# Local attention weights divided by their sums before they are turned, and outputs made already turned

**Profiler page.** The page is one execution under the profiler, slowest core; times in us unless marked ns, Lnnn a source line. Parts: engine busy times, 40 slices in busy tenths (PEclk is TensorE's granted clock), DMA queues, the critical chain, the costliest instruction groups (busy, mean ns, idle before and its releaser), DMA issues. The chain is left out here.

```text
span 2291.9 us, 48678 instructions
## 1 busy us (share of the span) xinstructions
PE 1751.4 (76%) x18176; PEld 1080.2 (47%) x18176; DVE 1396.4 (61%) x2755; ACT 1145.3 (50%) x1914; POOL 671.5 (29%) x697
## 2 busy tenths in 40 slices
PE   1789888766589898767658988975677899896774
PEld 0445445343355564435335555533445555553464
DVE  2877676375576665556655766646576576663731
ACT  1446545423367776531436776752155677663233
POOL 0434332022333323412322333341142333333202
PEclk9899999877899999977879999996788999998787
DMA  5300000032511111012341112012242111101354
GB/s 198 91 9 11 9 9 2 16 102 73 116 43 43 54 53 31 22 50 78 107 83 53 44 47 62 17 27 75 58 128 77 44 46 53 44 17 41 91 151 154
DMA packets 135002, 139.29 MB, mean 61 GB/s; under 512 B 27208, under 2 KB 118472, under 8 KB 134216
## 3 DMA queue, kind: packets, MB, share of 16 engines
q1 hardware_dynamic: 130656, 127.58, 20.3%
q0 software_dynamic: 4096, 8.40, 1.2%
HBM read 104.91 MB, written 28.90 MB: 58 GB/s over the span
## 5 line engine op out<-in xcount | busy, mean ns | idle before, releaser
L986 DVE TENSOR_REDUCE mx<-PS 128x2 f32<-128x1024 f32 (+3 forms) x384 | 361.9, 953 | 161.8 <-PE PS L790 88.2
L1134 ACT ACTIVATE P<-PS 128x1024 f32<-128x1024 f32 (+3 forms) x384 | 306.5, 811 | 240.9 <-PE PS L819 119.8
L856 PE MATMUL PS<-w_qkv,hT 128*128 128x512 f32 x384 | 205.4, 633 | 5.8 <-DVE rb L1021 4.0
L1258 POOL TENSOR_TENSOR nrm<-nrm,minus_half 128x16 f32<-128x16 f32 x64 | 195.4, 3053 | 5.3
L833 PE MATMUL PS<-P,Vst 128*9 128x512 f32 (+3 forms) x1536 | 166.4, 506 | 16.0 <-ACT P L1134 15.7
L1247 POOL COPY V_C<-V_A 64x520 f32<-64x520 f32 x56 | 36.0, 642 | 470.4 <-ACT V_A L1163 278.7
L815 PE MATMUL PS<-Qs,Ks 51*128 51x512 bf16 (+3 forms) x768 | 130.3, 341 | 52.9 <-DVE sm L1044 24.2
L790 PE MATMUL PS<-Ks,Qs 48*128 48x512 bf16 (+3 forms) x768 | 132.0, 340 | 39.7 <-DVE sm L1044 12.5
L459 ACT ACTIVATE h_exp<-PS,w_exp 128x128 f32<-128x128 f32 x368 | 104.6, 371 | 114.1 <-PE PS L419 113.5
L419 PE MATMUL PS<-xgT,w_exp 128*128 128x128 f32 x736 | 110.1, 299 | 57.4 <-DMA w_exp<-in_w_exp 56.5
L1041 DVE TENSOR_REDUCE mxl<-PS 128x4 f32<-128x512 f32 x128 | 82.4, 685 | 88.2 <-PE PS L888 87.9
(11 more groups left out here) (225 smaller groups left out, 4041.0 us busy)
## 6 DMA issues: line engine op xcount, KB each, us to landing
w_exp<-in_w_exp SPq DMA_DIRECT2D x92, 514.0 KB, 3.9
parts_dram<-parts SPq DMA_DIRECT2D x96, 128.0 KB, 2.4
xp<-xpos_dram SPq DMA_DIRECT2D x64, 128.0 KB, 2.2
Ks<-parts_dram SPq DMA_DIRECT2D x192, 32.0 KB
xg<-xg_dram SPq DMA_DIRECT2D x92, 64.0 KB, 3.2
y_dram<-y_exp SPq DMA_DIRECT2D x92, 64.0 KB, 3.6
Qs<-parts_dram SPq DMA_DIRECT2D x48, 96.0 KB
Ks<-parts_dram SPq DMA_DIRECT2D x96, 48.0 KB
```

The lines of the kernel that those rows point to most:

```text
L856: pe.matmul(bank(use, n), hT[:, 128 * i:128 * i + 128], w_qkv[:, l, INNER * third:INNER * third + INNER], start=True, stop=True).then_inc( ...
L986: dve.reduce_max(mx[:, G % 2, 2 * p:2 * p + 2, i % 4, lo // 512], two_banks(("ma", "mb"), m, hi - lo), AX.X).then_inc(S("max_read"), 1)
L1134: act.activation(P[:, n % NP, :, 0:hi - lo], two_banks(("ka", "kb"), n, hi - lo), ACT.Exp, scale=1.0 / math.sqrt(DH)).then_inc(S("exp"), 1)
L1258: pool.tensor_tensor(flat, flat, minus_half[:, 0:2 * LH], ALU.pow).then_inc(S("nrm"), 1)
```

**Old kernel.**

- median of 3 runs: 2306.3 us (2301.21 to 2308.79)
- the profiled execution: 2293.66 us, its span 2291.9 us
- TensorE busy (PE): 1751.4 us, 76%
- TensorE weight loads (PEld): 1080.2 us, 47%
- VectorE busy (DVE): 1396.4 us, 61%
- ScalarE busy (ACT): 1145.3 us, 50%
- GpSimd busy (POOL): 671.5 us, 29%
- granted TensorE clock, mean: 0.893

**Reference program.**

```python
def local_attention(q, k, v):
    ...
    bk, bv = (look_around(bk), look_around(bv))
    ...
    sim = jnp.einsum('bhwid,bhwjd->bhwij', bq, bk)
    ...
    sim = jnp.where(mask, -jnp.finfo(sim.dtype).max, sim)
    attn = jax.nn.softmax(sim, axis=-1)
    out = jnp.einsum('bhwij,bhwjd->bhwid', attn, bv)
    return out.reshape(b, h, n, d)

def _layer(x, wqkv, qs, ksc, wo, lg, lb, w1, b1, w2, b2):
    ...
    o = local_attention(q, k, v)
    o = o.transpose(0, 2, 1, 3).reshape(b, n, INNER)
    x = x + o @ wo
    ...
```

**Patch.** The exponentiated weights are summed by VectorE and divided by GpSimd while they lie token by token; then they are turned and copied as before. The product takes the values as the stationary operand (64 columns, without the column of ones) and the turned weights as the moving one, and its result has features on the partitions and tokens in the columns, in one PSUM bank for all heads. The step that turned the outputs on TensorE goes, and with it the two steps of division by VectorE; ScalarE copies the product as it is. The estimates and places in the scheduler are changed with the steps.

```diff
--- before.py
+++ after.py
@@ -570,7 +570,6 @@
                 PT = sb("PT", [128, LH, 128], F32, attn)
                 mxl = sb("mxl", [128, LH], F32, attn)
                 rd = sb("rd", [128, LH], F32, attn)
-                o_tok = sb("o_tok", [128, INNER], F32, attn)
                 oT = sb("oT", [128, 4, 128], F32, attn)
 
                 hs = sb("hs", [128, NT, D], F32, attn)
@@ -618,9 +617,8 @@
                             places += [(at + 9.0, "turn_y", j), (at + 11.0, "project_y", j), (at + 12.0, "add_y", j)]
                 for n in range(NJ):
                     for dt, step in ((-6, "tables"), (0, "k"), (0.9, "q"), (1.9, "v_tile"), (2.2, "rotate_k"), (3.3, "rotate_q"), (5.0, "squares"), (6.5, "add"),
-                                     (13.5, "turn_k"), (14.2, "turn_q"), (16.2, "scores"), (18.0, "less_max"), (21.5, "weights"),
-                                     (23.3, "turn_p1"), (24.2, "turn_p0"), (25.8, "values1"), (26.7, "values0"), (27.2, "over_sum1"),
-                                     (28.2, "over_sum0"), (30.2, "turn_o"), (32.0, "back"), (33.4, "xs")):
+                                     (13.5, "turn_k"), (14.2, "turn_q"), (16.2, "scores"), (18.0, "less_max"), (21.5, "weights"), (22.8, "sums"), (24.2, "over_sum"),
+                                     (26.3, "turn_p1"), (26.9, "turn_p0"), (28.5, "values0"), (29.7, "turn_o"), (31.0, "back"), (32.4, "xs")):
                         places.append((JOB_AT[n] + dt, step, n))
                 for f in range(NF):
                     at = JOB_AT[4 * f + 3] + 33.5
@@ -701,13 +699,13 @@
                     add("PE", "scores", n, 1.3, [("ACT", "turn_k", n), ("ACT", "turn_q", n)], uses=("s0", "s1"))
                     add("DVE", "less_max", n, 2.85, [("PE", "scores", n), n and ("PE", "turn_p0", n - 1)], frees=("s0", "s1"))
                     add("ACT", "weights", n, 1.06, [("DVE", "less_max", n)])
+                    add("DVE", "sums", n, 1.35, [("ACT", "weights", n), n and ("POOL", "over_sum", n - 1)])
+                    add("POOL", "over_sum", n, 1.95, [("DVE", "sums", n)])
                     for g in (1, 0):
-                        add("PE", f"turn_p{g}", n, 0.52, [("ACT", "weights", n), g == 0 and ("PE", "turn_p1", n)], uses=(f"p{g}",))
-                        add("ACT", f"turn_p{g}", n, 0.6, [("PE", f"turn_p{g}", n), n and ("PE", f"values{g}", n - 1)], frees=(f"p{g}",))
-                        add("PE", f"values{g}", n, 0.6, [("ACT", f"turn_p{g}", n), ("POOL", "v_tile", n), g == 0 and ("PE", "values1", n)], uses=(f"o{g}",))
-                        add("DVE", f"over_sum{g}", n, 0.65, [("PE", f"values{g}", n), n and ("PE", "turn_o", n - 1)], frees=(f"o{g}",))
-                    add("PE", "turn_o", n, 0.52, [("DVE", "over_sum1", n), ("DVE", "over_sum0", n)], uses=("to",))
-                    add("ACT", "turn_o", n, 0.6, [("PE", "turn_o", n), n and ("PE", "back", n - 1)], frees=("to",))
+                        add("PE", f"turn_p{g}", n, 0.52, [("POOL", "over_sum", n), g == 0 and ("PE", "turn_p1", n)], uses=(f"p{g}",))
+                        add("ACT", f"turn_p{g}", n, 0.6, [("PE", f"turn_p{g}", n), n and ("PE", "values0", n - 1)], frees=(f"p{g}",))
+                    add("PE", "values0", n, 1.2, [("ACT", "turn_p1", n), ("ACT", "turn_p0", n), ("POOL", "v_tile", n)], uses=("ot",))
+                    add("ACT", "turn_o", n, 0.6, [("PE", "values0", n), n and ("PE", "back", n - 1)], frees=("ot",))
                     add("PE", "back", n, 0.55, [("ACT", "turn_o", n)], uses=("bk",))
                     add("DVE", "xs", n, 0.28, [("PE", "back", n)], frees=("bk",))
                 for f in range(NF):
@@ -736,7 +734,7 @@
                 plan.run()
                 FREED = {"gx": "xgT", "ue": "e_gelu", "de": "y_exp", "cos": "rot_read", "sin": "rot_read", "v": "v_out", "ma": "max_read", "mb": "max_read", "m": "m_read", "ka": "exp", "kb": "exp",
                          "o": "y_part", "y": "yT", "py": "y_added", "k": "k_rot", "q": "q_rot", "vt": "v_a", "tk": "kT", "tq": "qT",
-                         "s0": "less_max", "s1": "less_max", "p1": "PT1", "p0": "PT0", "o1": "on1", "o0": "on0", "to": "oT", "bk": "xs",
+                         "s0": "less_max", "s1": "less_max", "p1": "PT1", "p0": "PT0", "ot": "oT", "bk": "xs",
                          "th": "hn", "ug": "gelu", "ua": "hid", "dn": "x_ffn", "hx": "hT1"}
                 bank_of = plan.bank_of
 
@@ -891,23 +889,20 @@
                             last.then_inc(S("scores"), 1)
 
                         def turn_p(g, n):
-                            pe.wait_ge(S("p"), n + 1)
+                            pe.wait_ge(S("p_over_sum"), n + 1)
                             turn(f"p{g}", n, [sm[:, 4 * g + c, :] for c in range(4)], f"p{g}_turned")
 
-                        def local_values(g, n):
-                            pe.wait_ge(S(f"PT{g}"), n + 1)
+                        def local_values(n):
+                            pe.wait_ge(S("PT1"), n + 1)
+                            pe.wait_ge(S("PT0"), n + 1)
                             pe.wait_ge(S("v_c"), n + 1)
-                            free_bank(f"o{g}", n)
+                            free_bank("ot", n)
                             for c in range(4):
                                 for w, V in ((0, V_C[:, n % 2]), (1, V_A[:, n % 3])):
-                                    last = pe.matmul(PS[64 * w:64 * w + 64, bank_of[f"o{g}", n], (LD + 1) * c:(LD + 1) * (c + 1)],
-                                                     PT[:, 4 * g + c, 64 * w:64 * w + 64], V[:, 2 * c + g, :], start=True, stop=True)
-                            last.then_inc(S(f"pv{g}"), 1)
-
-                        def turn_o(n):
-                            for g in (1, 0):
-                                pe.wait_ge(S(f"on{g}"), n + 1)
-                            turn("to", n, [o_tok[:, 128 * c:128 * c + 128] for c in range(4)], "o_turned")
+                                    for g in range(2):
+                                        last = pe.matmul(PS[LD * g:LD * g + LD, bank_of["ot", n], 128 * c + 64 * w:128 * c + 64 * w + 64],
+                                                         V[:, 2 * c + g, 0:LD], PT[:, 4 * g + c, 64 * w:64 * w + 64], start=True, stop=True)
+                            last.then_inc(S("pv0"), 1)
 
                         def back(n):
                             pe.wait_ge(S("oT"), n + 1)
@@ -946,8 +941,7 @@
                                  "k": k, "q": lambda n: project(n, "q", 0, "q_made"), "v_tile": lambda n: project(n, "vt", 2, "v_made"),
                                  "turn_k": turn_k, "turn_q": turn_q, "scores": scores,
                                  "turn_p1": lambda n: turn_p(1, n), "turn_p0": lambda n: turn_p(0, n),
-                                 "values1": lambda n: local_values(1, n), "values0": lambda n: local_values(0, n),
-                                 "turn_o": turn_o, "back": back, "turn_h": turn_h,
+                                 "values0": local_values, "back": back, "turn_h": turn_h,
                                  "up_g": lambda u: up(u, 1, "ug"), "up_a": lambda u: up(u, 0, "ua"), "down": down, "turn_x": turn_x}
                         if out_before is not None:
                             steps.update(tiles_on_tensor(pe, q, bank, free_bank))
@@ -1044,14 +1038,12 @@
                                 last = dve.tensor_tensor(sm[:, 4 * g:4 * g + 4, :], s[g], mxl[:, 4 * g:4 * g + 4].unsqueeze(2).to_broadcast([128, 4, 128]), ALU.subtract)
                             last.then_inc(S("less_max"), 1)
 
-                        def over_sum(g, n):
-                            dve.wait_ge(S(f"pv{g}"), n + 1)
+                        def sums(n):
+                            dve.wait_ge(S("p"), n + 1)
                             if n:
-                                dve.wait_ge(S("o_turned"), n)
-                            o = bank(f"o{g}", n, 0, 4 * (LD + 1)).rearrange("p (k s) -> p k s", k=4)
-                            link(dve.reciprocal(rd[:, 4 * g:4 * g + 4], o[:, :, LD]))
-                            dve.tensor_tensor(o_tok[:].rearrange("p (k g d) -> p k g d", k=4, g=2)[:, :, g, :], o[:, :, 0:LD],
-                                              rd[:, 4 * g:4 * g + 4].unsqueeze(2).to_broadcast([128, 4, LD]), ALU.mult).then_inc(S(f"on{g}"), 1)
+                                dve.wait_ge(S("p_over_sum"), n)
+                            link(dve.reduce_sum(rd[:], sm[:], AX.X))
+                            dve.reciprocal(rd[:], rd[:]).then_inc(S("rd"), 1)
 
                         def xs(n):
                             dve.wait_ge(S("back"), n + 1)
@@ -1099,7 +1091,7 @@
                         steps = {"rotate": rotate, "split": split, "maxima": maxima, "turn_max": minus_max, "normalise": normalise, "add_y": add_y,
                                  "rotate_k": lambda n: rotate_local(n, "k", 1, "sq_k", "k_rot"), "rotate_q": lambda n: rotate_local(n, "q", 0, "sq_q", "q_rot"),
```

(15 more changed lines are left out.)

**Predicted.** TensorE was taken as the engine others nearly always wait for in layer 0's mixed phase. From 2306 us, 27 us of removed turns came off and 5 us went back for later block ends: 2284 us, range 2256 to 2310.

**Effect.** The kernel now needs 1.8% more time.

| | before | after |
|---|---|---|
| median | 2307.3 us (2301.21 to 2308.79, 4 runs) | 2343.73 us (2338.52 to 2347.32, 4 runs) |
| ratio to before, 95% interval | | 1.0176 (1.0142 to 1.0211) |
| span of the profiled execution | 2291.9 us | 2336.8 us |
| granted TensorE clock, mean | 0.893 | 0.866 |

The change made the kernel slower by 1.8%, where 1% faster was forecast. The traced execution of before (2293.66 us) was 13.6 us faster than its median and that of after (2338.52 us) 5.2 us faster, so the two traces differ by 44.9 us and the medians by 36.4.

What follows compares the result with a forecast made beforehand.

Steps and rivals of the forecast that it cites:

- both with room: Mixed phase of layer 0: VectorE gains 11 to 12 us of work and GpSimd 124, both with room for it.
- The gain of 27 us from TensorE: Layer 0: of 40.2 us of removed output turns, about two thirds come off the span; TensorE's bubbles absorb the rest.
- The longer path of a tile: From weights to output, near 3 us more a tile, showing only at 16 block ends; 5 us given back.
- its rival: 16 block ends each show 3 us and GpSimd's queue delays norms: 48 us against 27, 2327 us; slower had chance 0.17.
- The rival's other half: GpSimd's in-order queue holds up the next tile's norms; part of the rival's 48 us; slower had chance 0.17.

Runs made afterwards that it cites:

- both steps short: Kernel after, same lists and waits, sums replaced by a maximum over 8 of 128 columns and division cut to 1 column: 2314.96 us, ratio 1.0060.
- the product alone: Kernel after without the sums and the division, outputs undivided, order planned anew: 2309.85 us, ratio 1.0034.

**Why the prediction was wrong.**

2284 us was forecast and 2343.73 measured. Of the difference, 27 us were to come off TensorE and didn't, and two new steps that were counted as free cost about 33.

**The main cause.** The slowdown comes from the two steps that the change adds for every tile, VectorE's sums and GpSimd's division: without them the kernel took 2309.85 us (1.0034 of before), with them 2343.73 us (1.0176). About half of the loss is a collision: GpSimd's long product over 128x1024 holds up VectorE's instructions that run beside it. With ten powers per partition in its place, which held GpSimd just as long (1.97 us against 1.90) but moved hardly any data, the kernel took 2322.66 us (1.0084, interval 1.0055 to 1.0113, against 1.0142 to 1.0211 with the division), about 21 us less. With the division cut to one column of 128 it took 2330.39 us (1.0102, an interval that overlaps that of 1.0084), so GpSimd's time itself costs nothing that these runs resolve. The trace has room for the 21 us: ten normalisations beside the division took 1.7 us more each and three additions of expert outputs 1.45 us more. The rest is in part VectorE's sums (cut short as well: 1.0102 to 1.0060, about 10 us, with overlapping intervals). The last 0.6% stays with both steps short; with neither step it was 1.0034 (0.9996 to 1.0073). No run divides it between the stops in the lists, the new order and the product.

This split holds for the lists of after. With both steps added to the kernel before, nothing taken away, the kernel took 2376.11 us (1.0347), while normalisations and additions there grew by only 8 us; VectorE was busy 88.9 us more. Why the steps cost that much there is open.

**The term that decided: "both with room".** The prediction added up busy time, 12 us more on VectorE and 124 on GpSimd, and held both for free, since VectorE was busy about 20 of 30 us and GpSimd 3 to 14. This step failed twice. VectorE got 48.7 us more and not 12: the normalisation at the block ends went from 20.9 to 47.3 us (387 to 800 ns an instruction), an instruction that takes 0.34 us alone taking 2.04 us beside the division; another, the addition of the expert outputs, went from 21.9 to 26.7 us. Some 10 us of the normalisation's growth come from the old scaling of q and k, which the new order put beside six of them, and stay when the division is short (30.1 us). And an engine with room still has a list in order: at a block end VectorE stood 7.08 us for a transfer (5.10 before) with the sums queued behind it, the normalisations that TensorE's next turn needed took 4.51 us in place of 1.11, and TensorE stood 5.99 and 3.58 us, where before it stood 3.89 and then not at all.

The sign was in the trace of before: one normalisation in 64 took 1.49 us there and not 0.34, beside the scaling of q and k, a GpSimd product of the same 128x1024 as the division.

The Trainium skill states this collision, in "SBUF — State Buffer", "Who interferes with whom": the pair of ports that VectorE and GpSimd share is an exclusive lock, whoever comes first has it for the whole instruction and the other blocks; operations with scalars per partition can take the pair, and those with two inputs in SBUF contend with GpSimd's reads. The traces agree: 0.34 us became 2.04 beside a product of 1.90, and when the normalisation was rewritten as two operations of two tensors, the second took 2.27 us in place of 0.69 and the kernel stayed at 2343.2 us. They differ for the powers, which ran 1.96 us on GpSimd: 34 normalisations beside them took 330 to 365 ns, so there no block for the whole instruction is seen.

**The gain of 27 us from TensorE.** The forecast was that two thirds of the 40.2 us of removed turns come off the time. The turns did go, and the products fell by 17.5 us of busy time besides. But nothing came off the time: the new product with nothing divided took 2309.85 us, and in before's own lists 2303.35 us (1.0007, 0.998 to 1.0035), with TensorE busy 38 and 29 us less than before (1713.2 and 1722.1 against 1751.4). In the third sample's layer 0 the latter had TensorE busy 5.1 us less and idle 10.6 us more. The prediction read 29.32 busy of 30 us as an engine that sets the pace; the runs show one that in total waits as much longer as its work is shorter. That it is the round trips with VectorE that set the pace is argued from the waits and not shown by a run: the key scores of the 16-head attention waited 65.0 us for VectorE with the product alone and 34.7 before, but only 40.3 with the product in before's lists, where nothing was gained either.

**The longer path of a tile.** A tile now waits for sums and division ahead of its turns. The prediction gave that about 3 us a tile and 5 us of the total, and its rival made it 48 us, 2327 in all, 17 us short of what was measured. Neither names what happened: with both steps in full but the turns not waiting for them the kernel took 2344.04 us, no less than after. In the fixed lists, the delay ahead of the turns costs nothing that shows; the steps cost wherever their result goes. The rival's other half, GpSimd's list holding up the norms of the next tile, isn't borne out either: with GpSimd's step as long as the division but off the data the ratio was 1.0084, and with the step cut short 1.0102.

**The clock.** It wasn't in the sum. In the four layer-0 stretches TensorE's busy time at the lower level (1.2 GHz) went from 121 to 225 us, and its idle time from 267 to 297. Two projections of one form took 1.02 us at the upper level and 2.08 at the lower, so half of the 104 us more, 52 us, is what the lower clock added, an estimate, beside some 37 us less work at full clock (busy time less half of that at the lower level: 1337.6 and 1300.8). These three, 30 + 52 - 37, make the 45 us by which layer 0 grew in the traces. The Trainium skill says in "TensorE: Matmul & The Clock Gate", "Part 1: The HAM clock gate", that throttled is the default and activity releases it; the trace agrees in that the clock was 0.56 and 0.59 in the 20 us around the two waits, and 1.00 ahead of them. This is accounting and not a cause, and no run held the clock by itself. It doesn't follow the loss from run to run: with the powers in place of the division, 21 us faster, the busy time at the lower level was 235 us, and with both steps short (1.0060) still 211. Nor does it follow the idle time in total, which was 279 us with the powers and 324 with the product alone, where only 143 us were busy at the lower level. What keeps the clock down in the lists of after is open.

**What to carry to other kernels.**

Busy shares don't say that an engine has room: ask what each added instruction runs beside. An elementwise product on GpSimd over a large tile can stall some of VectorE's instructions on SBUF, here normalisations, additions and products of two tensors, for about its whole length, so price it also by the VectorE rows that will overlap it, and look for instructions that grew though nobody touched them. And before counting on shorter work on the busiest engine, leave that work out once: here 40 us less of turns, tested so, brought nothing.

**What was not expected of the hardware.**

- One GpSimd product over 128x1024 (1.90 us) made a normalisation of 128x128 on VectorE take 2.04 us in place of 0.34; ten powers per partition, 1.96 us long, left it alone (34 normalisations beside them took 0.33 to 0.37 us).
- VectorE's operation with two SBUF inputs was stalled too, 2.27 us in place of 0.69, beside GpSimd's division or its scaling of q and k, and that product took 2.40 us in place of 1.90.
- The 2048 products with the values as the stationary operand kept TensorE busy 73.74 us in all, against 91.21 with the turned weights there and 65 columns moving. The clock is part of it: some 16 of the 91 us fell at the lower level, and none of the 74.
